# Ending the gathered part of a turn at destination 110, and key one-hots for ten tiles in one instruction

### What does this kernel compute?

```python
def _L0_gnn_ref(weight, ps_w, review_feat, cj, ci, src, dst):
    feat = weight * cj
    pa = jax.nn.sigmoid(review_feat @ ps_w.T)      # one weight per edge
    msg = pa * feat[src]
    h = jax.ops.segment_sum(msg, dst, num_segments=weight.shape[0])
    return h * ci

x = _layernorm(x + _L0_gnn_ref(x, L0_gnn_ps_w, edge_attr_64, node_vec1, node_vec1_n2, src, dst), axis=-1)
# three more layers over the same edges, with sums over dst (and, in one, over src)
```

### Which lines change?

The gathered part of a turn covers its first 110 destinations (55 tiles) in place of the first 125, with room for 30 rather than 34 gathers; the other 140 destinations (70 tiles) go by weighted key one-hots. KOH, LOH and KWH are made for two groups, ten tiles, by one instruction each, in a ring of seven slots of five tiles. The sums of both parts are turned back in one place, late in the next turn.

```diff
-BT = 34
-BE = BT * P
+GT = 30
+AT = 38
+BT = GT + AT
+GE = GT * P
+AE = AT * P
...
-SPLIT = BN // (2 * OG)
-FT = BN // 2
+FT = 55
+MID = BN // (2 * OG)
+SPLIT = FT // OG
+FD = 2 * FT
...
-LG = 7
-LR = -(-BT // LG)
+LG = 6
+LR = -(-GT // LG)
...
-ODDAT = {g: (6 * (g - 3) - max(0, g - 8), 6 * (g - 2) - max(0, g - 7)) for g in range(3, 12)}
+ODDAT = {g: (6 * (g - 2) - max(0, g - 7), 6 * (g - 1) - max(0, g - 6)) for g in range(2, 11)}
...
-            W = sb("W", [P, NB, BN], F32, lay0)
-            KOH = sb("KOH", [P, OG * OG, K2], F16, lay0)
+            W = sb("W", [P, NB, 2 * DT], F32, lay0)
+            KOH = sb("KOH", [P, 7 * OG, K2], F16, lay0)
...
+        def slot_of(g):
+            return 6 * OG if g == GR - 1 else g % 6 * OG
...
-                    ins = e.tensor_scalar(OHW[:, t, :], iota_f[:, 0:BN], dlc[:, t:t + 1], pac[:, 0, t:t + 1], ALU.is_equal, ALU.mult)
+                    ins = e.tensor_scalar(OHW[:, t, 0:FD], iota_f[:, 0:FD], dlc[:, t:t + 1], pac[:, t:t + 1], ALU.is_equal, ALU.mult)
...
                 for g in range(GR):
-                    need(e, win_ready, GR * i + g - OG + 1)
-                    v = step(one_hot(KOH, g, 0, K2), False)
-                    ins = one_hot(LOH, g, 1, P)
-                    if g >= SPLIT:
-                        e.wait_ge(dve_step, v)
-                        ins = weighted(g)
-                    ohr(ins)
+                    if g % 2 == 0:
+                        m = min(2, GR - g)
+                        need(e, win_ready, GR * i + (g - 4 if 6 <= g < GR - 1 else min(g - 5, 0)))
+                        v = step(one_hot(KOH, g, m * OG, 0, K2), False)
+                        ins = one_hot(LOH, g, m * OG, 1, P)
+                        if g + m > SPLIT:
+                            e.wait_ge(dve_step, v)
+                            ins = weighted(g, m * OG)
+                        ohr(ins, m)
...
-                    if g == 5 and not first:
-                        rows_stats(i - 1, 0)
...
-                    if g == 16 and not first:
-                        rows_stats(i - 1, 1)
+                    if g in (16, 17) and not first:
+                        rows_stats(i - 1, g - 16)
...
-                    if g == 19 and not last:
+                    if g == 20 and not last:
                         keys_kept(i + 1)
...
-                    ins = e.matmul(PS[0:D, 7, 320:320 + BN], Y[:, h, :], W[0:BN, h, :], start=h == 0, stop=h == NB - 1)
+                    ins = e.matmul(PS[0:D, 7, 320:320 + 2 * DT], Y[:, h, :], W[0:BN, h, :], start=h == 0, stop=h == NB - 1)
...
-                    ins = e.matmul(PS[0:D, 6, 0:BN], G[:, t, :], OHW[:, t, :], start=t == 0, stop=t == BT - 1)
+                    ins = e.matmul(PS[0:D, 6, 0:FD], G[:, t, :], OHW[:, t, 0:FD], start=t == 0, stop=t == GT - 1)
...
                     if g == SPLIT + 1 and not first:
-                        odd_turned(i - 1)
-                    if g == 17 and not last:
+                        turn_rows(i - 1)
+                    if g == 18 and not last:
+                        need(e, even_taken, i)
                         need(e, odd_taken, i)
                         turn_keys(i + 1)
-                    if g == 23:
-                        even_turned(i)
```

More of the change, by code:

```diff
@@ L179, in build @@
         degc = sb("degc", [BN, 2, NTB], F32)
-        wide = sb("wide", [D, 2, BN], F32)
+        wide = sb("wide", [D, 2 * BN], F32)
         degs = sb("degs", [BN, NB, NTB], F32)
@@ L201, in build @@
         RC = sb("RC", [BN, NB], F32)
[L203 to L206, removed]
+        srcc = sb("srcc", [P, 2, GT], I32)
+        dstc = sb("dstc", [P, GT], I32)
+        dlc = sb("dlc", [P, GT], F32)
+        pac = sb("pac", [P, BT], F32)
         KS = sb("KS", [BN, P], I32)
@@ L245, in build @@
         with ExitStack() as lay0:
-            W = sb("W", [P, NB, BN], F32, lay0)
-            KOH = sb("KOH", [P, OG * OG, K2], F16, lay0)
[L248 to L252, removed]
+            W = sb("W", [P, NB, 2 * DT], F32, lay0)
+            KOH = sb("KOH", [P, 7 * OG, K2], F16, lay0)
+            LOH = sb("LOH", [P, 7 * OG, P], F16, lay0)
+            KWH = sb("KWH", [P, 2, 7 * OG, K2], F16, lay0)
+            ea = sb("ea", [P, BT, D], F32, lay0)
+            G = sb("G", [P, GT, D], F32, lay0)
         ring = sb("ring", [P, 2 * CH, UC], BF16)
@@ L283, in build @@
         every = EW[:, 2, 0:TCOLS * P]
+        spans = [slice(0, GT), slice(GT, BT)]
         masks = [marks[:, c, :] for c in range(SCOLS)]
@@ L316, in build @@
         key_made, key_tr, keys_out, kpf_used = sem("key_made"), sem("key_tr"), sem("keys_out"), sem("kpf_used")
-        odd_summed, odd_flat, odd_done, odd_taken = sem("odd_summed"), sem("odd_flat"), sem("odd_done"), sem("odd_taken")
-        even_flat, even_done, even_taken = sem("even_flat"), sem("even_done"), sem("even_taken")
+        odd_summed, odd_flat, odd_taken = sem("odd_summed"), sem("odd_flat"), sem("odd_taken")
+        even_flat, even_taken, turned = sem("even_flat"), sem("even_taken"), sem("turned")
         dot_ready = sem("dot_ready")
@@ L355, in cnt_after @@
         def cnt_after(g):
-            return g + 1 + (1 if g >= SPLIT else 0)
+            return g + 1 + (1 if g >= MID else 0)
+        def slot_of(g):
+            return 6 * OG if g == GR - 1 else g % 6 * OG
         def tiles_of(r):
-            return min(LG, BT - r * LG)
+            return min(LG, GT - r * LG)
         def batch(n):
@@ L419, in _ @@
             step(e.tensor_copy(thr[:, :], thr_i[:, :]))
+            step(e.tensor_tensor(T3[:, 2, 0:P], every[:, WGRP * P:TCOLS * P], ident_f[:, :], ALU.mult))
+            step(e.tensor_reduce(thr[:, WGRP:TCOLS], T3[:, 2, 0:P], AX, ALU.add))
             e.wait_ge(in_samp, 16)
@@ L459, in _ @@
             step(e.tensor_copy(starts[:, :], below[:, :]), False)
-            step(e.tensor_scalar(bstart[:, :], below[:, WGRP:TCOLS], float(E - BE), None, ALU.min))
+            step(e.tensor_scalar(bstart[:, :], below[:, WGRP:TCOLS], float(E - AE), None, ALU.min))
             V["starts"] = st.now
@@ L504, in dot @@
                 e.wait_ge(ea_in[b], 16 * have)
-                half = BT // 2
-                for t in range(0, BT, half):
-                    ins = e.tensor_tensor(ea[:, b, t:t + half, :], ea[:, b, t:t + half, :],
+                half = (AT if b else GT) // 2
+                for t in (spans[b].start, spans[b].start + half):
+                    ins = e.tensor_tensor(ea[:, t:t + half, :], ea[:, t:t + half, :],
                                           psw[:, :].unsqueeze(1).to_broadcast([P, half, D]), ALU.mult)
@@ L512, in _ @@
             dot(1, 1)
-            dotr(e.tensor_reduce(pac[:, 1, :], ea[:, 1, :, :], AX, ALU.add))
+            dotr(e.tensor_reduce(pac[:, spans[1]], ea[:, spans[1], :], AX, ALU.add))
             dot(0, 1)
-            dotr(e.tensor_reduce(pac[:, 0, :], ea[:, 0, :, :], AX, ALU.add))
+            dotr(e.tensor_reduce(pac[:, spans[0]], ea[:, spans[0], :], AX, ALU.add))
             e.wait_ge(win_in, 16 * WGRP)
@@ L533, in _ @@
             step(e.tensor_reduce(over[0:TURNS, 4:5], gaps[:, 2, 0:BN], AX, ALU.add))
+            for k, (a, b, most) in enumerate(((0, FD, GE), (FD, 2 * BN, AE))):
+                step(e.tensor_scalar(gaps[:, 2, k:k + 1], ST[:, a:a + 1], float(E - AE), None, ALU.min))
+                step(e.tensor_tensor(gaps[:, 2, k:k + 1], ST[:, b:b + 1], gaps[:, 2, k:k + 1], ALU.subtract))
+                step(e.tensor_scalar(gaps[:, 2, k:k + 1], gaps[:, 2, k:k + 1], float(most), 0.0, ALU.subtract, ALU.max))
+            step(e.tensor_tensor(over[0:TURNS, 3:4], gaps[:, 2, 0:1], gaps[:, 2, 1:2], ALU.add))
             e.wait_ge(turned_all, 1)
-            turned = PS[:, 0, 0:6 * TURNS].rearrange("p (k i) -> p k i", i=TURNS)
+            table = PS[:, 0, 0:6 * TURNS].rearrange("p (k i) -> p k i", i=TURNS)
             step(e.memset(first_k[:, :], 0), False)
             step(e.memset(first_p[:, :], 0))
-            step(e.tensor_copy(first_k[:, 0:TURNS], turned[0:BN, 0, :]), False)
-            step(e.tensor_copy(first_p[:, 0:TURNS], turned[0:DT, 1, :]))
+            step(e.tensor_copy(first_k[:, 0:TURNS], table[0:BN, 0, :]), False)
+            step(e.tensor_copy(first_p[:, 0:TURNS], table[0:DT, 1, :]))
             step(e.tensor_copy(kidx[:, :], first_k[:, 0:1]), False)
@@ L542, in _ @@
             V["index"] = st.now
-            step(e.tensor_copy(ends[:, :, :], turned[0:BN, 2:4, :]), False)
+            step(e.tensor_copy(ends[:, :, :], table[0:BN, 2:4, :]), False)
             for b in range(2):
-                step(e.tensor_scalar(RC[:, :].rearrange("p (i b) -> p i b", b=2)[:, :, b], turned[0:BN, 4 + b, :], 1.0, None, ALU.max))
+                step(e.tensor_scalar(RC[:, :].rearrange("p (i b) -> p i b", b=2)[:, :, b], table[0:BN, 4 + b, :], 1.0, None, ALU.max))
             step(e.reciprocal(RC[:, :], RC[:, :]), False)
-            e.wait_ge(next_in, 32)
+            e.wait_ge(next_in, 16)
```

(108 more changed lines are left out.)

6 lines of the change are left out of this document (2 added, 4 removed).

### What did one profiled run look like?

How to read it: one execution, slowest core, us unless ns; L and a number is a source line. 1 busy time by engine, 2 the same in 40 slices (tenths; PEclk the granted TensorE clock), 3 DMA queues, 4 the chain that set the end, 5 groups by cost and what they waited for, 6 DMA issues and landing times.

```text
span 2289.0 us, 56168 instructions
## 1 busy us (share of the span) xinstructions
PE 1910.0 (83%) x17365; PEld 1420.7 (62%) x17365; DVE 1742.8 (76%) x4662; ACT 1199.0 (52%) x2702; POOL 1090.0 (48%) x946
## 2 busy tenths in 40 slices
PE   1038888888888888888888888889999999999998
PEld 1027777777777777777777777755555555555555
DVE  5779999999999999999999999835567654444322
ACT  0026776776776676677667767746656500011111
POOL 3637777777777777777777777500000000000001
PEclk9999988888888898888988989989999999999999
DMA  4424344444444444444444444357676698888984
GB/s 118 111 59 123 118 120 119 130 128 121 127 130 129 120 120 119 122 134 121 136 128 122 119 120 119 93 217 285 259 274 255 238 322 287 283 271 244 297 284 144
DMA packets 235425, 387.18 MB, mean 169 GB/s; under 512 B 63091, under 2 KB 172170, under 8 KB 228585
## 3 DMA queue, kind: packets, MB, share of 16 engines
q1 hardware_dynamic: 202918, 352.42, 45.5%
q0 software_dynamic: 32448, 34.04, 8.0%
HBM read 299.84 MB, written 86.43 MB: 169 GB/s over the span
## 4 chain that ended last, share of the span: by engine, by line
PE 40%; DVE 26%; issue 13%; POOL 12%; DMA 4%; ACT 4%; DVEq 1%; SPq 0%; ACTq 0%; POOLq 0%
PE PS L1709 26%; POOL G L964 11%; DVE KWH L652 5%; DVE OHW L668 5%; DVE KOH L642 4%; PE PS L1589 3%; DVE LOH L642 3%; DVE ea L605 3%; PE PS L1692 2%; PE PS L1613 2%; PE PS L1566 2%; PE PS L1579 2%; DMA PW<-pa_dram,pidx 2%; ACT spare L1468 1%; PE PS L1569 1%
## 5 line engine op out<-in xcount | busy, mean ns | idle before, releaser
L964 POOL DMA_INDIRECT G<-y_dram,srcc x850 | 985.5, 1159 | 318.7 <-issue 257.2
L1709 PE MATMUL PS<-ring,XB 125*128 125x500 fp8e4 (+1 forms) x3250 | 694.8, 369 | 3.6 <-DMA ring<-at_dram 3.6
L1347 ACT ACTIVATE pairs<-PS 128x500 fp8e4<-128x500 f32 (+1 forms) x650 | 394.7, 616 | 368.9 <-PE PS L1569 225.0
L1709 PEld LDWEIGHTS PS<-ring,XB 125*128 125x128 f16 x3250 | 318.9, 99 | 318.0 <-issue 7.4
L1566 PE MATMUL PS<-KOH,LOH 128*128 128x100 f16 x3125 | 394.0, 227 | 145.1 <-DVE KWH L652 88.3
L1566 PEld LDWEIGHTS PS<-KOH,LOH 128*128 128x128 f16 x3125 | 258.2, 108 | 232.6 <-issue 142.0
L1052 POOL DMA_DIRECT2D out<-OUTS x12 | 15.9, 1323 | 794.9 <-DVE OUTS L881 740.0
L1589 PE MATMUL PS<-W,Y 125*64 125x125 f32 x2500 | 344.3, 290 | 0.0
L1376 ACT ACTIVATE pairs<-PS 125x1024 fp8e4<-125x1024 f32 (+1 forms) x350 | 325.2, 929 | 24.1 <-PE PS L1579 22.6
L1589 PEld LDWEIGHTS PS<-W,Y 125*64 125x64 f32 x2500 | 289.5, 147 | 23.8 <-issue 2.7
L642 DVE TENSOR_TENSOR LOH<-iota_key,kl 128x640 f16<-128x640 f16 x625 | 301.3, 482 | 0.0
(11 more groups left out here) (217 smaller groups left out, 1723.5 us busy)
## 6 DMA issues: line engine op xcount, KB each, us to landing
ring<-at_dram SPq DMA_DIRECT2D x240, 640.0 KB, 5.4
ea<-edge_attr SPq DMA_DIRECT2D x52, 1088.0 KB
at_dram<-pairs SPq DMA_DIRECT2D x50, 800.0 KB
a_dram<-pairs SPq DMA_DIRECT2D x50, 768.0 KB
ring<-a_dram SPq DMA_DIRECT2D x60, 640.0 KB, 4.8
G<-y_dram,srcc POOLq DMA_INDIRECT x850
ring<-at_dram SPq DMA_DIRECT2D x20, 320.0 KB, 3.4
a_dram<-pairs SPq DMA_DIRECT2D x50, 32.0 KB
```

What stands on the lines that cost most here:

```text
L964: e.indirect_dma_start(out=to, out_offset=None, in_=table, in_offset=bass.IndirectOffsetOnAxis(ap=index, axis=axis)).then_inc(s, 16)
L1347: e.activation(to, frm, ACT.Copy, scale=CSC, saturate=False).then_inc(cnt_out, 1)
L1709: ins = e.matmul(sums, XB[:, PLANE[p], h, 0:P], moving, start=h == 0, stop=h == NB - 1)
```

### What were the times without the change?

| | before |
|---|---|
| time, median of 3 runs | 2290.47 us (2289.0 to 2292.77) |
| profiled execution: time, span | 2290.58 us, 2289.0 us |
| PE (TensorE matmul) busy | 1910.0 us, 83% |
| PEld (weight load) busy | 1420.7 us, 62% |
| DVE (VectorE) busy | 1742.8 us, 76% |
| ACT (ScalarE) busy | 1199.0 us, 52% |
| POOL (GpSimd) busy | 1090.0 us, 48% |
| chain that ended last, by engine | PE 40%, DVE 26%, issue 13%, POOL 12%, DMA 4%, ACT 4% |

### What happened to the run time?

Change in run time: -3.1%.

The changed kernel took 2216.80 us (median of 4 runs, 2213.99 to 2227.61) beside 2289.73 us for the kernel before (4 runs, 2287.38 to 2292.77): a ratio of 0.969, 95% interval 0.966 to 0.972, 72.9 us less.

The account below looks back on a forecast made before the run. VectorE bounds the turn, GpSimd right behind; VectorE saves about 4 us, but TensorE with ScalarE binds after some 2.5 us a turn, about 60 us over 25 turns, giving 2230 us, between 2196 and 2264.

Parts of the forecast that it names:

- VectorE bounds the turn, with GpSimd right behind; GpSimd loses about 6 us and stops binding.: In the 54.5 us turn, VectorE is busy 52.28 us, GpSimd 43.23 plus issue; four fewer gathers save GpSimd about 6 us.
- VectorE saves about 4 us a turn.: VectorE's savings on key one-hots, weighted one-hots and OHW calls, together about 4 us a turn.
- the key one-hots, put at 2.3 us saved: VectorE's KOH and LOH: 24 calls fewer, about 0.19 us fixed each, half of it hidden, save some 2.3 us a turn.
- The weighted one-hots, put at 0.4 us saved: VectorE's KWH: calls fall from 26 to 14 but cover seven tiles more, saving about 0.4 us a turn.
- The OHW calls, put at 1.5 us: On VectorE, four of 34 OHW calls go and the others shrink from 125 to 110 columns, saving some 1.5 us.
- TensorE, with ScalarE, becomes the bound after some 2.5 us a turn.: TensorE gains about 1 us of work; its 3.6 us wait for weighted one-hots limits the gain to some 2.5 us a turn.
- The layers behind the build do not change.: The layers that follow the build were to stay as they were, with no gain or loss there.
- The way to the other side, 14 matmuls that lengthen TensorE's turn.: 14 window matmuls cost their full 226 ns, 3.2 us; TensorE's turn grows 0.5 us, time about 2303 us; slower: chance 0.04.
- the cap: The predicted limit from TensorE with ScalarE: of VectorE's about 4 us, only some 2.5 us a turn shortens the turn.

### Why was the prediction right, and where it failed?

The main cause: in the kernel before, two engines each needed nearly the whole turn of 54.67 us. VectorE's own work took 54.35 us: that is the steady turn that was left when four gathers were taken out of the kernel before, and the rest of the turn, 0.32 us, was its wait for a key gather. GpSimd needed, per turn, 34 gathers of rows at 1.154 us and 0.303 us of idle issue time, 49.5 us, and about 3 us for the two key gathers, which fetch the next turn's keys and their weights: 52.5 us, beside a wait of 2.0 for TensorE to use the rows. The change shortened both, and neither alone was worth much. Four gathers fewer alone, with four tiles of rows not renewed: 2283.86 us, 8.7 less than before. Ten-tile one-hots, with the rows turned back later as in the change, but with 34 gathers: 2304.83 us, 12.3 more. Both of these: 2235.89 us, 54.8 less. The whole change, which also drops OHW work: 2216.80 us; and the whole change with four useless gathers added: 2302.49 us. On the changed kernel with 30 gathers the ten-tile instructions are worth some 56 us: without them the kernel took 2275.22 us, 17.3 below the kernel before in place of 72.9. They could only be worth that because the gathers had been cut.

The forecast was 2230 us, between 2196 and 2264, and the time came out at 2216.80. Point by point:

- *VectorE bounds the turn, with GpSimd right behind; GpSimd loses about 6 us and stops binding.* Right. GpSimd's wait for TensorE's use of the rows rose from 2.0 to 4.4 us in a shorter turn, and its lap fell from 52.5 to about 47 us: 30 gathers at 1.136 us and 0.286 us of issue time are 42.7 us, and the two key gathers with their issue took 4.3.
- *VectorE saves about 4 us a turn.* The mechanism was right, the sizes were off. Its turn went from 54.35 to 51.18 us, 3.2 us. The parts, each the time from an instruction's start to the next, summed over 20 turns, in the kernel with only the gathers cut and in the changed one: the key one-hots, put at 2.3 us saved, give 1.8 (KOH 8.37 to 7.43 us a turn, LOH 10.05 to 9.23). The weighted one-hots, put at 0.4 us saved, cost 0.1 more (8.45 to 8.54): seven more tiles take up what the merge saves, and the calls fell from 26 to 16, not to 14. The OHW calls, put at 1.5 us, give 1.2 (8.82 to 7.58). The writes of finished rows (XB) give 0.2 more.
- *TensorE, with ScalarE, becomes the bound after some 2.5 us a turn.* This step failed. With 70 of TensorE's matmuls a turn left out of the changed kernel the time stayed at 2216.82 us, and TensorE merely waited 148.5 us for one-hots in place of 93.3. The prediction made a floor of three things: TensorE's work, put at about 1 us more, which in the turns shown is 45.31 us for 45.20; its wait for weighted one-hots, 3.6 us a turn, as all that VectorE's saving could give back, which did not shrink and is 4.2 us; and its waits for ScalarE, 3.5 us a turn at the transposes, as fixed. These are 1.0 us a turn in the changed kernel. They were 3.3 with only the gathers cut, 1.9 with the gathered part ended at 110 and one-hots for five tiles, and 1.6 with the ten-tile instructions and 34 gathers, so they were never a floor; what shortens them was not tried apart. Nothing capped VectorE's saving: the turn fell by 3.5 us, 3.2 of VectorE's work and 0.3 of waits for the key gather, and not by 2.5, and the time by 72.9 us and not 60.
- *The layers behind the build do not change.* Right: 75.0 of the 76.7 us between the two profiled spans lie before the last turn begins.
- *The way to the other side, 14 matmuls that lengthen TensorE's turn.* It did not come: TensorE was busy 45.20 us of a turn before and 45.31 after.

That the forecast came within 14 us owes something to luck. VectorE's saving was put too high and the cap, which did not exist, took it down again: with 4 us in each of 25 turns and no cap the forecast would have been about 2190 us, below its own range.

The prediction added up savings of single engines and did not say that the parts of the change need each other. It did read that GpSimd waits only 2 us a turn; with this number, a saving on VectorE alone of 2.3 us (54.35 to 52.04 us, the mean turn with the ten-tile instructions and four gathers fewer) had to end in a wait, as the kernel with the ten-tile instructions and 34 gathers showed by 69.3 us of waits for the key gather.

The Trainium skill, Perfetto Trace Analysis, section Identifying the Most-Contended Engine, would optimize the engine with the highest occupancy first; that was VectorE, 52.28 of 54.50 us, with GpSimd at 43.23. Shortening VectorE's work with all 34 gathers kept made this kernel 12.3 us slower. Here the measurement decides: GpSimd's issue gaps of 0.3 us a gather are not in its busy time, and with them its lap came within 2 us of VectorE's work.

What stays open: why the ten-tile instructions with 34 gathers were slower than the kernel before and not equal to it. By the starts of VectorE's key copies, one a turn, 2.7 us of the difference are there before the first turn and 9.8 us three turns later (304.89 for 295.07 us), and the mean turn after that is 0.31 us longer. GpSimd's lap, added up as above, is 53.5 us there for 52.5 before, and the two key gathers are the difference, 3.9 us a turn for 2.9. Which of the later key transposes and the coarser batches makes them slower was not tried apart.

### What carries over to other kernels?

When two engines in a loop both need nearly its whole length, as here within about 2 us, a saving on one of them cannot be priced alone: take each engine's lap as its busy time plus its issue time, without its waits for other engines, and expect the gain of a change to end at the second longest lap. Two signs stood in the trace before: the second engine's wait was small, 2.0 us a turn, and turns varied from 53.96 to 56.10 us though VectorE's work in them is the same; in the two kernels where VectorE alone was the bound nearly every turn took the same time, 54.35 or 51.18 us. A wait between two other engines, such as TensorE's for ScalarE, was not a constant of the turn here, 3.5 us before and 1.0 after, and should not be added to an engine's work as a floor.

### What was not expected of the hardware?

An indirect gather of 128 rows holds GpSimd for 0.94 us in 25 of the 66 seen between 600 and 700 us of the kernel before, but now and then for 2.4 us, and the four added at the end of a round took 1.68 us each where the mean of the others was 1.09. The time goes with what VectorE runs meanwhile. Two gathers of the kernel before, one beside a sum of VectorE (pac) and one beside its one-hots, from the timelines of both engines:

```profile
739.29 0.95 POOL L964 DMA_INDIRECT G<-y_dram,srcc  x1 [0.30 <-issue]
739.40 2.42 DVE L608 TENSOR_REDUCE pac<-ea 128x34 f32<-128x2176 f32 x1
...
748.28 2.42 POOL L964 DMA_INDIRECT G<-y_dram,srcc  x1 [0.30 <-issue]
748.35 0.40 DVE L642 TENSOR_TENSOR KOH<-iota_key,kl 128x500 f16<-128x500 f16 x1
748.67 0.48 DVE L642 TENSOR_TENSOR LOH<-iota_key,kl 128x640 f16<-128x640 f16 x1
```

Of that kernel's gathers between 200 and 1330 us, the key gathers with them, 41 have the sum beside them for at least 0.85 of their first 0.94 us, and all of these took 0.94 to 0.95 us; 329 have key one-hots or weighted ones there, and they took 1.32 us in the mean and up to 3.32. In the changed kernel it is 0.94 us in the mean for 66 and 1.36 for 240. So the two laps are not independent: how long GpSimd's is goes with what VectorE runs beside it. What holds the gathers was not tried apart.

OHW with 110 columns for 125 is recorded at 363 ns for 360, yet by starts it holds VectorE for 0.247 us for 0.254 in the median: means of overlapping records hide small savings, and starts show them.
